# Gated time mix with a routed mixture of experts: the order of TensorE's work in the last sums

### What is the reference?

```python
xn = layernorm(x)
s = attn(xn, ...)                    # normalised again, mixed with the token before, Wk, Wv, Wr, a scan over time, Wo; returns xn + y
routed = einsum('teh,te->th', y, comb)   # two of eight experts per token, y of each, weighted by comb
shared = silu(xn @ sw_gate) * (xn @ sw_up) @ sw_down
out = x + s * silu(routed + shared)
```

### Which lines change?

TensorE makes the shared part of a group one place later: S4 after F2 and not after F1, S5 after F3, S6 after F4, S7 after F5. Each keeps the wait for the same product (S4 for product 0, and so on). The order becomes S0 S1 S2 S3 F0 F1 F2, wait for product 0, S4, F3, wait for product 1, S5, F4, wait for product 2, S6, F5, wait for product 3, S7, F6, F7. No instruction is added or removed, and no other engine's list changes.

```diff
@@ -1371,9 +1371,9 @@
             for g in range(GROUPS):
                 for t in range(GT):
                     first_part(g, t)
-                if g >= 1 and g + 3 < GROUPS:
-                    pe.wait_ge(gated_set, g)
-                    shared_parts(g + 3)
+                if g >= 2 and g + 2 < GROUPS:
+                    pe.wait_ge(gated_set, g - 1)
+                    shared_parts(g + 2)
```

### Where does the old version spend its time?

The page is one execution under the profiler, slowest core; times in us unless marked ns, Lnnn a source line. Parts: engine busy times, 40 slices in busy tenths (PEclk is TensorE's granted clock), DMA queues, the critical chain, the costliest instruction groups (busy, mean ns, idle before and its releaser), DMA issues.

```text
span 367.4 us, 6400 instructions
## 1 busy us (share of the span) xinstructions
PE 311.7 (85%) x1663; PEld 233.2 (63%) x1663; DVE 273.5 (74%) x717; ACT 210.9 (57%) x511; POOL 191.8 (52%) x198
## 2 busy tenths in 40 slices
PE   5597989867998999999989999999999997766620
PEld 5374756323555556556558999999999985555520
DVE  3887778999899999999955787878787860433390
ACT  3697787837756857856227777777777650121130
POOL 3214172007788777777743666666667661222270
PEclk9699899996999999999999999999999999587995
DMA  7979995002222212212252767777677624994233
GB/s 236 383 312 308 300 291 156 1 0 102 86 80 80 86 60 86 85 59 88 72 156 51 231 172 247 222 215 211 207 237 228 208 77 133 380 387 151 93 111 119
DMA packets 44097, 61.60 MB, mean 168 GB/s; under 512 B 4637, under 2 KB 35232, under 8 KB 43808
## 3 DMA queue, kind: packets, MB, share of 16 engines
q1 hardware_dynamic: 37152, 44.32, 39.6%
q0 software_dynamic: 6480, 16.85, 12.4%
q10 hardware_dynamic: 432, 0.02, 0.1%
HBM read 30.76 MB, written 31.33 MB: 169 GB/s over the span
## 4 chain that ended last, share of the span: by engine, by line
PE 64%; DVE 16%; ACT 6%; issue 5%; DMA 5%; POOL 1%; SPq 1%; ACTq 0%; DVEq 0%; POOLq 0%
PE bank L1188 17%; PE bank L1095 9%; PE bank L1097 9%; PE bank L1096 9%; PE bank L1300 5%; PE bank L1353 3%; PE bank L1348 3%; ACT rows L480 3%; DVE bank L1048 3%; DMA wx_lo<-expert_rows 2%; PE bank L1319 2%; PE bank L1107 2%; PE bank L1202 2%; DVE rows L1057 2%; DMA rows<-x 2%
## 5 line engine op out<-in xcount | busy, mean ns | idle before, releaser
L437 POOL DMA_INDIRECT sorted_rows<-rows,place x64 | 68.0, 1062 | 42.9 <-issue 42.9
L449 POOL DMA_INDIRECT expert_rows<-scratch,dest x71 | 70.0, 986 | 38.1 <-issue 20.0
L1188 PE MATMUL bank<-scratch,wa 128*128 128x512 f32 x96 | 45.1, 614 | 3.7 <-DVE scratch L933 2.1
L1095 PE MATMUL bank<-wx_hi,in_hi 128*128 x142 | 46.1, 325 | 0.4 <-DVE in_lo L1018 0.3
L1097 PE MATMUL bank<-wx_hi,in_lo 128*128 x142 | 40.0, 282 | 0.0
L1096 PE MATMUL bank<-wx_lo,in_hi 128*128 x142 | 39.9, 281 | 0.0
L1018 DVE TENSOR_TENSOR in_lo<-bank,in_hi 128x256 fp32r<-128x256 f32 x71 | 29.9, 422 | 13.1 <-ACT in_hi L666 12.2
L692 ACT ACTIVATE bank<-bank 128x1024 f32<-128x1024 f32 (+1 forms) x9 | 8.2, 913 | 46.5 <-DVE bank L1048 46.5
L671 ACT ACTIVATE scratch<-bank 128x128 f32<-128x128 f32 x71 | 19.8, 278 | 23.5 <-PE bank L1097 23.4
L1188 PEld LDWEIGHTS bank<-scratch,wa 128*128 128x128 f32 x96 | 18.1, 197 | 23.5 <-issue 21.0
L1188 PE MATMUL bank<-xring,wa 128*128 128x512 f32 x64 | 29.7, 597 | 3.1 <-ACT scratch L592 2.3
(11 more groups left out here) (196 smaller groups left out, 864.8 us busy)
## 6 DMA issues: line engine op xcount, KB each, us to landing
sorted_rows<-pad_row SPq DMA_DIRECT2D x1, 9159.0 KB, 34.1
xring<-sorted_rows SPq DMA_DIRECT2D x71, 129.0 KB, 2.6
rows<-x SPq DMA_DIRECT2D x8, 512.0 KB, 8.4
wx_lo<-expert_rows SPq DMA_DIRECT2D x4, 1024.0 KB, 11.7
scratch<-expert_w SPq DMA_DIRECT2D x2, 1536.0 KB, 11.8
wx_hi<-expert_rows SPq DMA_DIRECT2D x3, 1024.0 KB, 13.5
scratch<-x SPq DMA_DIRECT2D x5, 512.0 KB
out<-scratch SPq DMA_DIRECT2D x5, 512.0 KB, 2.9
```

Of the source, the lines that this page charges most:

```text
L437: nc.gpsimd.indirect_dma_start(sorted_rows, bass.IndirectOffsetOnAxis(ap=place[:, t:t + 1], axis=0), rows[:, t, :], None).then_inc(scatter ...
L449: nc.gpsimd.indirect_dma_start(expert_rows, bass.IndirectOffsetOnAxis(ap=dest[:, r:r + 1], axis=0), yring[:, r % YRING, :], None, bounds_c ...
L1095: nc.tensor.matmul(out_ap, hi_l, hi_r, start=first_, stop=False)
L1188: mm = nc.tensor.matmul(bank[:, bank_no, :], wa[:, w, k, d * P:(d + 1) * P], mixed[:, k * GROUP:(k + 1) * GROUP], start=k == 0, stop=k == ...
```

### What were the times without the change?

| what | us |
|---|---|
| median of three runs | 365.2 |
| lowest and highest | 365.01 and 367.17 |
| the profiled execution, its own time | 369.13 |
| its span in the trace | 367.4 |

### Faster or slower?

New time over old: 0.9644, so faster.

The changed kernel takes 353.16 us (median of four runs, 352.95 to 353.56) beside 366.19 us of the kernel before (365.01 to 367.67): ratio 0.9644, 95% interval 0.9599 to 0.9688. That is 13.0 us less (11.4 to 14.7); 13.6 us and 351.6 us were forecast. A run more than 1.5% above the fastest of its kernel is left out of ratios and intervals, which concerns one run of e7_one and three of the kernel before in the last job.

The account below looks back on a forecast made before the run. A TensorE-VectorE loop without overlap was taken as the bound. Waits 8.6, half clock 3.8 and 1.2 at F6 and S7 make 13.6 us: 365.2 - 13.6 = 351.6 us, range 348.8 to 356.2.

Parts of the forecast that it names:

- The loop as the bound, and that it opens: Last sums: TensorE and VectorE alternate without overlap, TensorE idling 2.87 us a turn; moving S removes three such waits, 8.6 us.
- No wait at S4, S5, S6, S7; 1.74 us a step, eight steps, 13.9 us: TensorE from F2's end to F6's end: eight steps back to back at full clock, products ready 0.6 us early.
- The rest of VectorE's list, 8.14 us, unchanged: VectorE from sum 6 to the last add: stays 8.14 us, its inputs coming sooner than needed.
- Loads, outputs and GpSimd cost nothing: Around the last sums: loads land ahead of use, GpSimd's 2.17 us add fits 3.5 us turns, outputs taken at nothing.
- F1 and F2, 6.50 us: TensorE's start of the last sums: F1 from 316.75, then F2 in 2.72 us while the clock rises, ending at 323.25.
- The clock term, 3.8 us: TensorE after idle waits: half-clock stretches at S5 with F3 and at S6 disappear, giving 3.8 us.
- the 1.2: End of the last sums: 1.2 us gained from F6 standing done before VectorE reached sum 6, and from S7's start.
- The third rival: TensorE's last sums: only the waits are gained, timed runs lacking the half-clock stretches; 355.4 us, chance 0.15.
- the clock did not stay low: First rival, TensorE's new list: clock stays at half level throughout, 1.4 us slower, 366.6 us, chance 0.03.
- the rule: Skill page on TensorE's clock: a list going round the four PSUM bank pairs would not get its full clock.
- The second rival: Loads into the last F steps set the pace: group 7's load taking twice 10.5 us gives 357.7 us; chance 0.04.

Follow-up runs that it names:

- e7_one: Kernel before with only S4 moved behind F2, S5 to S7 left where they stood: 363.36 us, ratio 0.9905.
- e4_dve: Kernel before, TensorE's order untouched, with VectorE's product of group g-1 put ahead of sum g: 356.44 us, ratio 0.973.
- e2_strict: Changed kernel's order, with each S waiting for one product more than it needs: 370.48 us, ratio 1.0122 to the kernel before.
- e1_fill: Kernel before with eight matmuls by zeros added ahead of each wait for products 1, 2 and 3: 364.32 us, ratio 0.9938.
- e3_later: Changed kernel with S4 to S7 each one place later again: 351.86 us, ratio 0.9605 to the kernel before.
- e12_after_again: The changed kernel run once more, unaltered, in a later job: 354.15 us, ratio 0.9654 to the kernel before.
- e5_double: Changed kernel with eight matmuls by zeros added behind each of S4 to S7: 360.92 us, ratio 0.9826 to the kernel before.

### Why the prediction held, point by point, and which terms were off

**The loop as the bound, and that it opens:** right. It was shown from four sides: opened at the other link it also goes (e4_dve), closed again in the new order it comes back (e2_strict), filled it persists (e1_fill), and a part of the change shortens one wait and no other (e7_one, by its trace; its time fits a larger gain too).

**No wait at S4, S5, S6, S7; 1.74 us a step, eight steps, 13.9 us:** right, 13.83 measured (320.77 to 334.60). VectorE has 0.66 us to spare in each turn, against 0.6.

**The rest of VectorE's list, 8.14 us, unchanged:** right, 8.15 (334.62 to 342.77).

**Loads, outputs and GpSimd cost nothing:** right, no wait for a load past F1. It was close: one place further (e3_later) and F3 waits for its load.

**F1 and F2, 6.50 us:** mis-sized, 5.35 us. The clock rose at the end of F1 and not within the step behind it. This term moves from one execution to the next, whatever the order: the two steps behind that load took 5.35 us again in e12_after_again, 6.32 in e5_double and 6.55 in e2_strict, and with TensorE's order of before 6.15 in e4_dve and 6.38 in e1_fill. Together with F1's earlier start (1.33 us, of which 0.70 is group 1's load, 7.78 us and not 8.48, and 0.63 lies ahead of the last sums, where nothing was changed) this is the 2.5 us by which the last add came sooner than forecast, 342.77 and not 345.3.

**The clock term, 3.8 us:** too large. By e1_fill the clock is worth 1.6 to 2.3 us in the medians. The profiled execution was longer than each of the four timed runs of before, and slow matmuls were part of why; I carried its two half-clock stretches over to the median whole. The term also held something that isn't the clock. At the full clock a step that starts after a wait takes 1.99 us and not 1.73, so 0.5 of the 3.8 is the start of S5 and of S6 (S7's stood in the 1.2), and each turn loses 2.87 + 0.26 without any slow matmul. Three turns are 9.4 us, F6 standing done before sum 6 is 1.0, the clock 1.6 to 2.3: 12.0 to 12.7 of the 13.0 measured; the rest is within the interval. The third rival (all waits, no clock) stood too far the other way.

**How close the number came:** partly luck. The mechanism gives most of it, but the clock's part was 1.0 to 1.7 us too large (3.3 against 1.6 to 2.3), and the two profiled executions lie 16.2 us apart and not 13.6. Of the 1.6 us between 351.6 and 353.16 only 0.6 is the gain; 1.0 is the median of before, 366.19 with its fourth run and not 365.2.

**The rivals:** the clock did not stay low. It was 1.00 for the 14.30 us in which the new list goes round the four pairs of banks. The Trainium skill's page "TensorE: Matmul & The Clock Gate", in "A second HAM failure mode: psum-queue depth-cycling", describes a clock that goes up and down when TensorE idles for moments between groups of matmuls that cycle through banks. The trace of before has both, the cycling and the waits, and agrees (0.50 after two of three waits of 2.87 us). The trace of after has the cycling without the waits, and the clock stays up. I had held the rule against the wrong kernel of the two. The second rival's 357.7 us was also priced too high: VectorE comes to the first half of F7 only 2.7 us after sum 6 begins (350.84 and 353.54 in the trace of before), so a load that is 6.1 us late would have cost about 4.3 us, by my estimate from these rows.

### What carries over to other kernels?

When two engines alternate in a chain, look at which step of the other engine a wait really hangs on: moving a producer behind one more piece of independent work costs one line, and it pays until the first engine is busy throughout. In-order queues on both sides make the loop, so it can be cut on either; choose the side that leaves the longer engine without waits (here a turn of 3.46 us against 3.9). After that the order still matters by whole steps: put work that needs nothing (here S4) where a load would be waited for, and push what is not needed for the last long chain behind it.

### What did the runs show of the hardware that was not expected?

- Idle stretches of the same length did not treat the clock alike: behind three waits of 2.87 us it was at the half level twice and at the full one once, and in e2_strict behind four such waits once at the half level and three times at the full one. The kernel before spread from 364.83 to 369.04 us over seventeen runs, its mean granted clock being 0.948 in three of the five shortest and 0.939 and 0.931 in the two longest.
- More matmuls made the kernel faster: 24 of them in the waits, and the turns shrank from 8.3 to 6.60 us.
- Eight matmuls of 128x256 by fp32 take 1.73 us behind others and 1.99 us as the first after a wait, at the same full clock.
